# Local attention's output projection as twelve rounded products, with high and low parts of the outputs

### What is the reference?

```python
def _layer(x, wqkv, qs, ksc, wo, lg, lb, w1, b1, w2, b2):
    h = shift_token(x)
    q, k, v = jnp.split(h @ wqkv, 3, axis=-1)
    q, k, v = (to_heads(q), to_heads(k), to_heads(v))
    q, k = rotary_xpos(l2norm(q) * qs, l2norm(k) * ksc)
    o = local_attention(q, k, v)          # softmax over the own and the previous window
    o = o.transpose(0, 2, 1, 3).reshape(b, n, INNER)
    x = x + o @ wo                        # the projection that is changed: 512 -> 256
    ...                                   # feed-forward with w1, w2
```

### What was edited?

`wo` is loaded in its rounded high part, and a new tile `wo_low` holds the low part. ACT's copy of the outputs now rounds them (high part) and stands near the end of the body of tile t, for tile t-1, instead of at the start of the next one. A new step on DVE subtracts the high part from PSUM (low part), after the last normalisation and before the rotations. The projection runs twelve rounded products: high x high, high x low, low x high for each of four chunks. To make room, the masks share memory with other tiles, and the load of the low weights comes behind the wait for `x2_done`, which now precedes two pairs of input loads.

```diff
-        self.wo = sb("wo_local", [P, KIN, C])
+        self.wo = sb("wo_local", [P, KIN, C], F32R)
...
-        o_t = sb("o_t2", [P, PAIRS, P])
+        o_parts = sb("o_parts", [P, 2, PAIRS, P], F32R)
+        wo_low = sb("wo_low", [P, KIN, C], F32R)
...
-                for i in range(1, 4):
-                    pair(i)
+                pair(1)
                 if stage:
                     sp.wait_ge(stage.q["x2_done"], GROUPS + P0 + START)
+                W.load_output_part(sp, S, wo_low, layer, 1)
+                for i in range(2, 4):
+                    pair(i)
...
                 def project(t, more):
...
-                    pe.wait_ge(q["o_done"], at(t) + 1 + START)
-                    for x in range(KIN):
-                        last = pe.matmul(in_ps[:, 1, 0:C], o_t[:, x, :], wo[:, x, :], start=x == 0, stop=x == KIN - 1)
+                    pe.wait_ge(q["wo"], 32 * (layer + 1) + START)
+                    pe.wait_ge(q["o_done"], 2 * at(t) + 2 + START)
+                    terms = [(x, o_part, weight) for x in range(KIN) for o_part, weight in ((0, wo), (0, wo_low), (1, wo))]
+                    for i, (x, o_part, weight) in enumerate(terms):
+                        last = pe.matmul(in_ps[:, 1, 0:C], o_parts[:, o_part, x, :], weight[:, x, :], start=i == 0, stop=i == len(terms) - 1)
                     last.then_inc(q["y_ready"], 1)
...
                 def copy_output(t):
                     act.wait_ge(q["pv_done"], 4 * at(t) + 4 + P0 + START)
                     act.wait_ge(q["y_ready"], at(t) + START)
-                    act.activation(o_t[:, :, :].rearrange("p x n -> p (x n)"), o_ps[:, :], ACT.Copy).then_inc(q["o_done"], 1)
+                    act.activation(o_parts[:, 0, :, :].rearrange("p x n -> p (x n)"), o_ps[:, :], ACT.Copy).then_inc(q["o_done"], 1)
...
                     begins, second = first and t == 0, first and t == 1
-                    if not begins and not second:
-                        copy_output(t - 2)
                     if more:
                         make_squares(t + 1)
...
                     exponentials(t, p, 3)
+                    if more and not begins:
+                        copy_output(t - 1)
                     if more:
                         make_keys(t + 1, 1 - p)
                         make_queries(t + 1)
...
+                def low_output(t):
+                    dve.wait_ge(q["o_done"], 2 * at(t) + 1 + START)
+                    dve.tensor_tensor(o_parts[:, 1, :, :].rearrange("p x n -> p (x n)"), o_ps[:, :],
+                                      o_parts[:, 0, :, :].rearrange("p x n -> p (x n)").bitcast(F32), ALU.subtract).then_inc(q["o_done"], 1)
...
                     if not more:
                         ahead.norm(dve, G0, 0)
                     maxima(t, p, 1)
+                    if not more:
+                        low_output(t - 1)
...
                     normalise(t, 3)
+                    if more and not begins:
+                        low_output(t - 1)
                     if more >= 2:
                         rotate_queries(t + 2)
                         rotate_keys(t + 2)
...
                 residual(LAST - 1)
+                low_output(LAST)
                 ahead.low(dve, G0)
                 residual(LAST)
```

More of the change, by code:

```diff
@@ L89, in __init__ @@
         self.rstd2, self.centre2, self.offset2 = sb("rstd2", [P, 2, GT]), sb("centre2", [P, 2, GT]), sb("offset2", [P, 2, GT])
-        self.mask_n, self.mask_t = sb("mask_n", [P, P], BF16), sb("mask_t", [P, P], BF16)
+        self.masks = sb("masks", [P, 2 * P], BF16)
+        self.mask_n, self.mask_t = self.masks[:, 0:P], self.masks[:, P:2 * P]
         self.x3 = sb("x3", [P, B * XS, C])
@@ L1355, in load_output, with load_output_part @@
     def load_output(self, eng, S, io, layer):
-        first, q = layer * PER_LAYER, S.local
-        eng.dma_start(self.wo[:, :, :].rearrange("p k n -> p (k n)"), io["pieces"][ds(first + WO_PIECE, 1), :, 0:KIN * C].rearrange("o p n -> p (o n)")).then_inc(q["wo"], 16)
+        self.load_output_part(eng, S, self.wo, layer, 0)
+    def load_output_part(self, eng, S, dst, layer, part):
+        source = S.pieces[part, ds(layer * PER_LAYER + WO_PIECE, 1), :, 0:KIN * C]
+        eng.dma_start(dst[:, :, :].rearrange("p k n -> p (k n)").bitcast(F32), source.rearrange("o p n -> p (o n)")).then_inc(S.local["wo"], 16)
     def load_up(self, eng, S, io, layer):
@@ L1474, in local_attention_phase @@
         w, wo, table, scale = W.w, W.wo, W.table, W.scale
-        mask_even = sb("mask_even", [P, NT // 2, 2 * P], BF16)
-        mask_odd = sb("mask_odd", [P, 1, 2 * P], BF16)
+        mask_even = W.scale[:, :, :].rearrange("p k d -> p (k d)").bitcast(BF16).rearrange("p (m n) -> p m n", m=2)
+        mask_odd = S.masks[:, :].unsqueeze(1)
         h = S.h_local
@@ L1606, in scores @@
                     pe.wait_ge(q["p_done"], 4 * at(t) + 2 * half + P0 + START)
-                    mask = mask_odd[:, :, :] if p else mask_even[:, ds(t // 2 % (NT // 2), 1), :]
+                    mask = mask_odd[:, :, :] if p else mask_even[:, ds((t // 2 % (NT // 2) + NT // 2 - 1) // (NT // 2), 1), :]
                     for a in range(2):
@@ L1635, in weigh @@
                         pe.wait_ge(q["v_done"], at(t) + 1 + START)
-                        pe.wait_ge(q["o_done"], at(t) + START)
+                        pe.wait_ge(q["o_done"], 2 * at(t) + START)
                     pe.wait_ge(q["pt_done"], 4 * at(t) + x + 1 + START)
@@ L1693, in _ @@
                 make_values(0, 0)
-                pe.wait_ge(q["wo"], 16 * (layer + 1) + START)
+                pe.wait_ge(q["wo"], 32 * layer + 16 + START)
                 pe.wait_ge(S.masks_in, 32 * (layer + 1))
@@ L2221, in program @@
                 S.ff_input = FeedForwardInput(nc, both, S, W, layer)
+                last_rows.close()
                 local_attention_phase(nc, S, W, io, layer, stage if layer == 0 else None)
-                last_rows.close()
                 feed_forward_phase(nc, S, W, io, layer, out if layer == DEPTH - 1 else None)
@@ L2302, in host_arrays @@
     own, before, none = later, np.ascontiguousarray(np.where(np.arange(P)[None, :] < np.arange(P)[:, None], NEG, 0.0)), np.full((P, P), NEG)
-    even = np.stack([np.concatenate([own, before if m else none], 1) for m in range(NT // 2)])
+    even = np.stack([np.concatenate([own, before if m else none], 1) for m in range(2)])
     a["mask_even"], a["mask_odd"] = even.astype(np.float32), np.concatenate([before, own], 1)[None].astype(np.float32)
```

### Where does the old version spend its time?

How to read it: one execution, slowest core, us unless ns; L and a number is a source line. 1 busy time by engine, 2 the same in 40 slices (tenths; PEclk the granted TensorE clock), 3 DMA queues, 4 the chain that set the end, 5 groups by cost and what they waited for, 6 DMA issues and landing times. The chain is left out here.

```text
span 2558.1 us, 45710 instructions
## 1 busy us (share of the span) xinstructions
PE 2393.1 (94%) x13816; PEld 1501.4 (59%) x13816; DVE 2048.6 (80%) x4229; ACT 1591.0 (62%) x3509; POOL 883.5 (35%) x922
## 2 busy tenths in 40 slices
PE   6676999999999999997999999999979999999998
PEld 3333444444444444445777777688857777777887
DVE  5888999999999999967777777765657777776676
ACT  3542777777777777753676666644436767666443
POOL 2222344555444555446334333200033343332000
PEclk8786999999999999998999999999989999999999
DMA  3344345455545545454000000040020000001121
GB/s 125 125 123 147 115 118 140 123 137 140 162 117 135 129 127 146 140 183 126 17 18 17 17 22 16 18 139 26 3 67 9 10 9 9 9 11 50 45 64 58
DMA packets 124542, 204.23 MB, mean 80 GB/s; under 512 B 22290, under 2 KB 71762, under 8 KB 121074
## 3 DMA queue, kind: packets, MB, share of 16 engines
q1 hardware_dynamic: 113522, 175.50, 24.0%
q0 software_dynamic: 8656, 21.21, 3.0%
q10 hardware_dynamic: 2240, 6.04, 0.6%
HBM read 124.67 MB, written 54.13 MB: 70 GB/s over the span
## 5 line engine op out<-in xcount | busy, mean ns | idle before, releaser
L1159 ACT ACTIVATE probs<-st_ps 128x512 f32<-128x512 f32 (+3 forms) x640 | 340.5, 532 | 233.9 <-PE o_ps L1103 106.0
L1216 DVE SCALAR_TENSOR_TENSOR geo_x<-geo_rows,kp_t 128x512 f32<-128x512 f32 (+3 forms) x576 | 434.0, 794 | 25.5 <-ACT probs L1163 24.2
L1193 DVE TENSOR_REDUCE chunk_max<-a_ps 128x1 f32<-128x512 f32 (+3 forms) x640 | 361.3, 599 | 24.1 <-PE a_ps L1071 16.1
L1163 ACT ACTIVATE probs<-geo_x 128x512 f32<-128x512 f32 (+3 forms) x640 | 359.4, 561 | 0.7 <-POOL geo_x L1008 0.6
L1568 PE MATMUL local_in_ps<-w_local,local_ht 128*128 128x512 f32 x1152 | 319.2, 416 | 4.4 <-DVE local_ht L1810 4.4
L1744 ACT ACTIVATE local_probs<-local_s_ps,local_bias,local_inv 128x256 f32<-128x256 f32 x512 | 284.6, 569 | 34.3 <-DVE local_bias L1852 34.3
L2063 PE MATMUL ff_ag_ps<-ff_ht_parts,w 128*128 128x512 f32 (+1 forms) x1056 | 254.2, 398 | 4.0 <-PEq L1519 2.3
L1103 PE MATMUL o_ps<-probs,vx_ 128*33 128x512 f32 (+3 forms) x1280 | 257.0, 536 | 0.0
L1103 PE MATMUL o_ps<-probs,vx_first 128*33 128x512 f32 (+3 forms) x1280 | 256.8, 535 | 0.0
L1568 PEld LDWEIGHTS local_in_ps<-w_local,local_ht 128*128 128x128 f32 x1152 | 208.3, 194 | 42.5 <-DVE local_ht L1810 2.8
L1932 POOL TENSOR_TENSOR local_qk_nat<-local_rot_c,local_rot_s 128x512 f32<-128x512 f32 x64 | 83.4, 1302 | 429.0 <-DVE local_rot_s L1822 429.0
(11 more groups left out here) (206 smaller groups left out, 4692.2 us busy)
## 6 DMA issues: line engine op xcount, KB each, us to landing
geo_rows<-geo SPq DMA_DIRECT2D x64, 512.0 KB, 7.5
piece_lo<-in_pieces POOLq DMA_DIRECT2D x15, 768.0 KB, 5.0
weight_parts<-piece_hi SPq DMA_DIRECT2D x15, 768.0 KB, 3.4
weight_parts<-piece_lo SPq DMA_DIRECT2D x15, 768.0 KB, 6.1
raw<-out_t SPq DMA_DIRECT2D x128, 64.0 KB
shares_in<-shares SPq DMA_DIRECT2D x64, 128.0 KB, 4.7
q_first<-q_parts SPq DMA_DIRECT2D x24, 256.0 KB, 4.0
k_first<-k_parts SPq DMA_DIRECT2D x24, 256.0 KB, 6.3
```

The source lines that it names most:

```text
L1159: act.activation(probs[:, s % PSLOTS, 0, off:GTOK], st_ps[:, (b * NB + s) % STBANKS, off:GTOK], ACT.Exp).then_inc(q["st_used"], 1)
L1163: act.activation(probs[:, s % PSLOTS, 1, off:GTOK], geo_x[:, s % GSLOTS, off:GTOK], ACT.Exp).then_inc(q["probs_ready"], 1)
L1193: dve.reduce_max(chunk_max[:, it, c:c + 1], a_ps[:, n % ABANKS, 0:width], AX.X).then_inc(q["a_used"], 1)
L1216: dve.scalar_tensor_tensor(out[:, off:GTOK], geo[:, 1, at], kp_t[:, j, ds(b, 1)].rearrange("p o -> p o"), geo[:, 0, at], ALU.add, ALU.mult ...
```

### How fast was the old version?

| what | value |
|---|---|
| median of three runs | 2565.36 us (2557.04 to 2570.27) |
| the profiled execution, its own time | 2560.19 us |
| its span in the profile | 2558.1 us |
| granted TensorE clock, mean | 0.967 |
| PE busy | 2393.1 us, 94% |
| PE weight loads busy | 1501.4 us, 59% |
| DVE busy | 2048.6 us, 80% |
| ACT busy | 1591.0 us, 62% |
| POOL busy | 883.5 us, 35% |

### Did it help?

Change in run time: +0.66%.

The changed kernel takes 2579.4 us (median of 9 runs, 2575.5 to 2584.3) against 2562.0 us for the kernel before (9 runs, the three of the table above among them): 17.4 us more, a ratio of 1.0066 with a 95% interval of 1.0054 to 1.0079. It is slower, as was forecast, and the time lies inside the range of 2574 to 2612 us, but the loss is only half of the 33 us that the sum had. What missed is the cost per tile.

What follows compares the result with a forecast made beforehand. The prediction took DVE and ACT to set the tile period, PE close behind. From 2565 us, 60 tiles x 0.57 = 34 us, plus 2 to 4 for ends and load, minus 4 for clock, gave 2599; stated 2598, range 2574 to 2612.

Steps and rivals of the forecast that it cites:

- A shorter projection only lengthens PE's wait for the exponentials: On PE, the projection lies between the first half's scores and the wait on ACT; 0.36 us less only lengthens that wait.
- DVE and ACT set the turn, and PE follows with little to spare: Steady local-attention tile: second scores wait for ACT's exponentials, these for DVE's maxima, which start at 1416.33 as the rotations end.
- The projection gets 0.36 us shorter: PE, per tile: projection now 1.89 us; twelve rounded 256-column products at 0.127 us each take 1.53 us.
- Moving ACT's copy is free: The 0.61 us copy on ACT only moves from an idle stretch to before the keys' copy, a delay they can bear.
- The delay of 0.3 us that was forecast for the keys' copy: On ACT, the moved copy of the outputs was to delay keys and queries by about 0.3 us.
- The subtraction adds 0.55 to 0.6 us a tile: DVE gains 0.69 us before the rotations; maxima, exponentials and second scores come 0.55 to 0.6 us later, lengthening the period.
- The smaller terms: Two exposed tile ends and a later input load at layer 0's start, 2 to 4 us; lower-clock tiles hide part, -4.
- The way in which it would have been faster, DVE's time falling into waits: DVE's 0.69 us fits into waits, PE is the limit, 23 us come off: 2542 us; faster by over 0.5%: chance 0.08.

### Why the prediction had the sign right and the size wrong

The main cause of the outcome is the subtraction of 128x512 elements that the change puts on VectorE (DVE) between the last normalisation of a tile and the rotations. It occupies DVE for 0.60 us a tile, 0.33 us of which replace waits for TensorE (PE), and the tile's turn (from one tile's first maxima to the next one's) grows from 14.42 to 14.70 us; over the 62 turns of two layers that is 62 x 0.283 = 17.5 us, and the time rose by 17.4 (2562.0 to 2579.4 us). That these two agree to 0.1 us is in part chance: with the first and last turns of each layer counted as they are, the two traces differ by 16.8 us. With the subtraction cut to 2 of 512 columns and everything else kept, the kernel took 2561.8 us and the turn was 14.42 us again.

**A shorter projection only lengthens PE's wait for the exponentials: right.** From 1300 to 1600 us PE's matmuls waited 1.7 us there in the trace before and 14.3 us in the trace after. With the projection put back to four plain float32 products the kernel took 2581.1 us, and the turn stayed at 14.69 us.

**DVE and ACT set the turn, and PE follows with little to spare: wrong for the larger part of the turn.** From a tile's second scores to the next tile's first maxima PE had the longer path before: its scores ended 10.52 us after the start of the second scores, and the maxima started at 10.57 us. DVE's path alone would have let them start at 10.24 us, so it was DVE that followed, with 0.33 us to spare. Only the rest of the turn, 3.85 us from the first maxima to the second scores, went through DVE's maxima and ACT's exponentials. With the subtraction DVE's path takes 10.84 us and passes PE's by 0.27 us.

**The projection gets 0.36 us shorter: right in direction, nearly right in size.** PE was done with it 0.31 us earlier (2.51 us in place of 2.82 from the start of the transposes ahead of it), and with the plain float32 products put back PE's wait was 0.32 us shorter (0.42 us in place of 0.74). The records alone show 1.66 us in place of 1.89. As the projection isn't on the path, none of this moved the time.

**Moving ACT's copy is free: right.** The copy now stands ahead of the keys' and queries' copies. With the subtraction cut to 2 columns, and the copy where the change put it, the turn was that of before to 0.01 us. The delay of 0.3 us that was forecast for the keys' copy was about 0.08 us: it started 7.28 us after the start of the second scores, where it had started 7.20 us after them.

**The subtraction adds 0.55 to 0.6 us a tile: the step that failed, by a factor of two.** This term made 34 us of the sum and measured 0.283 us a tile, 17.5 us. It rested on the step above, that DVE was full and on the path. The prediction added up recorded lengths: the rotation that begins at 1414.91 with 0.69 and 0.74 us of records seemed to end at 1416.34, just where the maxima began, so DVE seemed full. But consecutive DVE records overlap. In the changed kernel, where no wait lies between them, the same rotation takes 1.27 us from its start to the maxima's, and the one before it 1.26 us to the next. Before, the distances were 1.42 and 1.44 us. So 0.15 us of wait was hidden where the prediction saw none, and 0.18 us where it saw 0.1. Against the 0.60 us that the subtraction takes, 0.33 us of reserve leaves 0.27. Two runs show that it is a reserve and not a cheaper subtraction: over 256 columns it took 0.33 us and cost nothing (2563.5 us, turn 14.43 us), and done twice the second one cost 0.58 us (2620.0 us, turn 15.28 us).

The Trainium skill's page Perfetto Trace Analysis, section Optimizing Scalar/DVE Operations, says that the latency that a profile shows for such an instruction holds a write acknowledgement that overlaps with the next instruction. The trace agrees in kind: a record of 0.69 us, and the next operation 0.60 us after its start.

**The smaller terms.** The prediction allowed 2 to 4 us for the ends of the layers and took 4 us off for stretches at a lower clock. The last step between tiles grew by 0.63 us in each layer (13.09 to 13.72 us), and the later load of inputs in layer 0 didn't show: the first two steps grew by 0.13 and 0.23 us. In the stretch from 1300 to 1600 us the granted clock was 1.00 in both traces, so no clock hid anything there. A further 3.4 us of the distance between 2598 and 2579.4 us is the base: the three first runs of the kernel before had a median of 2565.4 us, nine had 2562.0. That the measured time still lies between the stated 2574 and 2612 us is owed to the width of this range and not to the sum.

**The way in which it would have been faster, DVE's time falling into waits: half true.** The waits were there, but 0.33 us of them for 0.60 us of work; and even the run with almost no subtraction wasn't faster than before, since PE's shorter work lies outside the loop that sets the turn (it ends ahead of PE's wait for the exponentials).

### What carries over to other kernels?

Two engines can both seem full over the same stretch, and only the longer path sets the time: measure both from a common start (here 10.57 us through PE and 10.24 us through DVE), and the difference is what the other engine can take for nothing. Price an operation that is added to a busy engine by the distance between starts in a back-to-back stretch, and look for waits by comparing distances between starts, not by the gap that is left between one record's end and the next one's start: a row that seems to begin just when the last one ends may hide a wait. Then compare the added work with the sum of the waits that follow it in the loop; half the subtraction was free here, the whole cost less than half of its length, and a second one cost all of it. Work saved on an engine ahead of a wait for another engine is worth nothing, whatever its share of busy time (PE was busy 94% of the span).

### What did the runs show of the hardware?

Back-to-back DVE operations with a 128x512 float32 source in PSUM were recorded as 0.69 us and followed each other at 0.60 us. At 128x256 the record was 0.42 us and the distance 0.33; at 128x2, 0.15 and 0.09. So about 0.06 to 0.09 us of each record lies under the next one, at any of these widths. ACT's copy of the outputs, 128x512, took 0.61 us before, when it wrote float32, and 0.63 us after, when it wrote the rounded type; the type isn't shown to be the reason, as the two copies behind it kept their types and went from 0.60 to 0.64 and 0.65 us. At a granted clock of 1.00, four plain float32 products of 256 columns were recorded over 1.89 us and twelve rounded ones over 1.66 us. Behind the same transposes PE was done with the twelve 0.31 us earlier.
